# The last chunk of the experts' second product in plain float32

### What is the reference?

```python
def _L0_ffn_ref(x, keys, w1, b1, w2, b2, rw, rb):
    E, TOP_K = (16, 4)
    ...
    topv, topi = jax.lax.top_k(logits, TOP_K)
    w = jax.nn.softmax(topv, axis=-1)
    hidden = jax.nn.gelu(jnp.einsum('bld,efd->blef', x, w1) + b1, approximate=False)
    exp_out = jnp.einsum('blef,edf->bled', hidden, w2) + b2
    sel = jnp.take_along_axis(exp_out, topi[..., None], axis=2)
    return jnp.sum(w[..., None] * sel, axis=2)
x = x + _L0_ffn_ref(_layernorm(x, axis=-1), ...)    # x is (4, 512, 128), F is 512
```

### What was edited?

Of the second product's four chunks of 128 hidden values, the last is computed as one plain float32 matmul from the raw weights in the ring and the unsplit hidden values. So the second weight's high and low parts are made for three chunks (128x384), and of the second pair of hidden chunks only one is split (128x512). The ring slot and the unsplit hidden values are read by this product, so their reuse waits for the expert's output.

```diff
@@ -60,6 +60,7 @@
 W_COLS = FT * P
 EXPERTS_ALL = E0 + E1
 RING = 4
+SPLIT = (FT - 1) * P
 UNIT = H8 * KEYS
 GROUP = 4
 TOPK_STEPS = TOP1 // 8 // 2
@@ -407,6 +408,10 @@
         def raw(n, part):
             return ring[:, n % RING, part * W_COLS:(part + 1) * W_COLS]
 
+        def whole_hidden(e, f):
+            c = (e // THREADS % 2 * FT + f) * SEQ
+            return big[:, e % THREADS, c:c + SEQ]
+
         def bias1(e, f):
             a, w = SMALL["b1_0"]
             return sm[:, a + e * FT + f:a + e * FT + f + 1]
@@ -504,7 +509,7 @@
                         repack("X1", 1)
                     if n >= RING:
 
-                        sp.wait_ge(*after("w2 parts" if n - RING < E0 else "expert out", n - RING))
+                        sp.wait_ge(*after("expert out", n - RING))
                     sp.dma_start(ring[:, n % RING, :], experts[n]).then_inc(w_in[n % RING], 16)
                     if RING + THREADS <= n < E0 + RING:
                         gate_row_load(n - RING)
@@ -832,10 +837,13 @@
                             if f % 2 == 0:
                                 pe.wait_ge(*after("hidden parts", e, f // 2))
                             cols, own = slice(f * P, (f + 1) * P), slice(f * SEQ, (f + 1) * SEQ)
+                            if f == FT - 1:
+                                ins = nc.tensor.matmul(tb[:, s, :], raw(e, 1)[:, cols], whole_hidden(e, f),
+                                                       start=False, stop=True)
+                                continue
                             for n, (w, m) in enumerate(parts(w2h[:, e % 2, cols], w2l[:, e % 2, cols], hh[:, s, own],
                                                              hl[:, s, own])):
-                                ins = nc.tensor.matmul(tb[:, s, :], w, m, start=(f == n == 0),
-                                                       stop=(f == FT - 1 and n == 2))
+                                ins = nc.tensor.matmul(tb[:, s, :], w, m, start=(f == n == 0), stop=False)
                         ins.then_inc(*t.tick("expert out", e))
 
                     hidden(0, 0)
@@ -1203,7 +1211,8 @@
                     if n >= 2:
 
                         act.wait_ge(*(after("expert out", n - 2) if part else after("w1 used", n - 2)))
-                    nc.scalar.activation(high[:, n % 2, :], raw(n, part), ACT.Copy)\
+                    cols = slice(0, SPLIT if part else W_COLS)
+                    nc.scalar.activation(high[:, n % 2, cols], raw(n, part)[:, cols], ACT.Copy)\
                         .then_inc(*a.tick(f"w{part + 1} high", n))
 
                 def norm(st, s):
@@ -1309,7 +1318,8 @@
                             act.wait_ge(*after("hidden in", e, f))
                             if e >= 2 * THREADS:
 
-                                act.wait_ge(*after("hidden parts", e - 2 * THREADS, part))
+                                act.wait_ge(*after(*(("expert out", e - 2 * THREADS) if part else
+                                                     ("hidden parts", e - 2 * THREADS, part))))
                             nc.scalar.activation(big[:, s, (slot_ + f) * SEQ:(slot_ + f + 1) * SEQ], sc[:, s, f % 2, :],
                                                  ACT.Gelu, bias=bias1(e, f)).then_inc(*a.tick("hidden", e, f))
                             read(s, "ab"[f % 2], st, e, f)
@@ -1319,8 +1329,7 @@
 
                                 act.wait_ge(*after("expert out", e - THREADS))
                             act.wait_ge(*a.now())
-                            nc.scalar.activation(hh[:, s, 2 * SEQ:4 * SEQ],
-                                                 big[:, s, (slot_ + 2) * SEQ:(slot_ + 4) * SEQ], ACT.Copy)\
+                            nc.scalar.activation(hh[:, s, 2 * SEQ:3 * SEQ], whole_hidden(e, 2), ACT.Copy)\
                                 .then_inc(*a.tick("hidden high", e))
 
                     if s == 1:
@@ -1764,7 +1773,8 @@
                             in_parts(hh[:, p, own], hl[:, p, own], src, "hidden parts", e, part)
                         else:
                             dve.wait_ge(*after("hidden high", e))
-                            nc.vector.tensor_tensor(hl[:, p, own], src, exact(hh[:, p, own]), ALU.subtract)\
+                            own = slice(2 * SEQ, 3 * SEQ)
+                            nc.vector.tensor_tensor(hl[:, p, own], whole_hidden(e, 2), exact(hh[:, p, own]), ALU.subtract)\
                                 .then_inc(*v.tick("hidden parts", e, part))
 
                     total = yT[:, :, :].rearrange("p s q -> p (s q)")
@@ -2141,7 +2151,9 @@
 
                     high, low = ((w1h, w1l), (w2h, w2l))[part]
                     pool.wait_ge(*after(f"w{part + 1} high", n))
-                    nc.gpsimd.tensor_tensor(low[:, n % 2, :], raw(n, part), exact(high[:, n % 2, :]), ALU.subtract)\
+                    cols = slice(0, SPLIT if part else W_COLS)
+                    nc.gpsimd.tensor_tensor(low[:, n % 2, cols], raw(n, part)[:, cols], exact(high[:, n % 2, cols]),
+                                            ALU.subtract)\
                         .then_inc(*g.tick(f"w{part + 1} parts", n))
 
                 def router(st, s):
```

### Where does the old version spend its time?

How to read it: one execution, slowest core, us unless ns; L and a number is a source line. 1 busy time by engine, 2 the same in 40 slices (tenths; PEclk the granted TensorE clock), 3 DMA queues, 4 the chain that set the end, 5 groups by cost and what they waited for, 6 DMA issues and landing times.

```text
span 456.7 us, 6251 instructions; the slowest of 8 cores (451.5 to 456.7 us)
## 1 busy us (share of the span) xinstructions
PE 365.2 (80%) x1918; PEld 282.4 (62%) x1918; DVE 338.5 (74%) x1264; ACT 207.6 (45%) x459; POOL 191.3 (42%) x185
## 2 busy tenths in 40 slices
PE   6879979999999957794997995575455898697676
PEld 2569847888776634592676983463244687467556
DVE  5793457899999955936985727999999979448461
ACT  2445568777777702533531442333122576156022
POOL 4152402888999921421303100676638751000120
PEclk9999989898999976999998897557657999899796
DMA  8800324379555630000112000010000000000000
GB/s 210 283 1 1 91 43 119 90 171 265 145 132 125 146 81 0 0 1 1 47 49 91 1 0 2 23 33 1 1 1 1 1 2 1 1 0 1 1 0 13
DMA packets 11064, 24.86 MB, mean 54 GB/s; under 512 B 894, under 2 KB 5398, under 8 KB 10775
## 3 DMA queue, kind: packets, MB, share of 16 engines
q1 hardware_dynamic: 11011, 24.45, 20.2%
q10 hardware_dynamic: 20, 0.01, 0.0%
HBM read 23.35 MB, written 1.11 MB: 54 GB/s over the span
## 4 chain that ended last, share of the span: by engine, by line
PE 46%; DVE 28%; POOL 12%; ACT 6%; DMA 5%; issue 3%; SPq 0%; POOLq 0%; DVEq 0%; ACTq 0%
DVE selection L1608 8%; POOL w_low L2144 6%; PE scores L822 5%; PE result L697 5%; DVE m8b L1603 4%; PE scores L650 4%; PE turned L837 3%; PE result L880 3%; PE scores L861 3%; PE scores L999 3%; POOL yT L2171 3%; PE turned L670 2%; DVE probabilities L1626 2%; DMA expert_ring<-in_experts 2%; DVE mx L1624 2%
## 5 line engine op out<-in xcount | busy, mean ns | idle before, releaser
L2144 POOL TENSOR_TENSOR w_low<-expert_ring,w_high 128x512 fp32r<-128x512 f32 x32 | 55.0, 1738 | 28.8 <-ACT w_high L1206 28.8
L2073 POOL TENSOR_TENSOR rstd<-ve,minus_half 128x2 f32<-128x2 f32 (+1 forms) x16 | 10.7, 672 | 113.4 <-DVE ve L1540 113.4
L1313 ACT ACTIVATE big<-scores,small_weights 128x512 f32<-128x512 f32 x64 | 42.1, 682 | 21.5 <-PE scores L822 20.9
L1608 DVE MATCH_REPLACE8 selection<-m8b,selection 128x77 f32<-128x77 f32 x192 | 40.3, 228 | 0.0
L650 PE MATMUL scores<-keys_X_X,gate_rows 128*128 128x308 f32 x64 | 25.9, 541 | 17.2 <-ACT probabilities L1253 15.9
L2133 POOL TENSOR_TENSOR probabilities<-probabilities,rs 128x616 f32<-128x616 f32 (+1 forms) x20 | 22.1, 1112 | 39.8 <-DVE rs L1639 39.8
L670 PE MATMUL turned<-ident,probabilities 128*128 128x128 f32 (+2 forms) x130 | 22.9, 301 | 18.9 <-POOL probabilities L2115 7.3
L697 PE MATMUL result<-values_X_X,big 128*128 128x128 f32 x260 | 36.6, 293 | 0.7 <-ACT big L1244 0.7
L697 PEld LDWEIGHTS result<-values_X_X,big 128*128 128x128 f32 x260 | 34.9, 209 | 2.3 <-ACT big L1244 1.5
L1244 ACT ACTIVATE big<-turned 128x384 f32<-128x384 f32 (+2 forms) x40 | 20.2, 512 | 34.9 <-PE turned L670 34.9
L670 PEld LDWEIGHTS turned<-ident,probabilities 128*128 128x128 f32 (+2 forms) x130 | 15.7, 150 | 28.8 <-issue 18.6
(11 more groups left out here) (271 smaller groups left out, 922.3 us busy)
## 6 DMA issues: line engine op xcount, KB each, us to landing
expert_ring<-in_experts SPq DMA_DIRECT2D x24, 512.0 KB, 4.1
gate_rows<-gates_by_row SPq DMA_DIRECT2D x16, 256.0 KB, 5.9
head_weights<-in_heads SPq DMA_DIRECT2D x1, 2048.0 KB, 14.0
head_weights<-in_heads3F SPq DMA_DIRECT2D x1, 2048.0 KB, 12.7
small_weights<-in_small SPq DMA_DIRECT2D x1, 832.0 KB, 8.1
values_by_rows<-values_X_X SPq DMA_DIRECT2D x1, 616.0 KB
values_X_X<-values_by_rows SPq DMA_DIRECT2D x1, 576.0 KB
values_by_rows<-values_X_X SPq DMA_DIRECT2D x1, 308.0 KB
```

The costliest lines, as they stand in the source:

```text
L1313: nc.scalar.activation(big[:, s, (slot_ + f) * SEQ:(slot_ + f + 1) * SEQ], sc[:, s, f % 2, :], ACT.Gelu, bias=bias1(e, f)).then_inc(*a.tic ...
L1608: nc.vector.match_replace(work, m8[:, s, h, :], src, TAKEN).then_inc(*v.tick())
L2144: nc.gpsimd.tensor_tensor(low[:, n % 2, :], raw(n, part), exact(high[:, n % 2, :]), ALU.subtract)\
```

### What were the times without the change?

| | |
|---|---|
| time, median of 3 runs | 458.57 us |
| the profiled execution's own time | 458.42 us |
| span of the profile, slowest core | 456.7 us |
| busy: PE, DVE, ACT, POOL | 365.2, 338.5, 207.6, 191.3 us |
| 114 to 126 us, busy of 12: PE, DVE, ACT, POOL | 11.86, 11.93, 9.12, 11.71 us |
| granted TensorE clock, 114 to 126 us (78 to 90 us) | 0.96 (0.83) |
| `w_low` on POOL, 128x512, mean | 1738 ns |
| `hidden_low` L1767 on DVE, 128x1024, mean | 1923 ns |
| `hidden_high` L1322 on ACT, 128x1024, mean of 66 to 160 us | 1060 ns |
| fp32r product L837, 128x512, `hidden_low,w_high`, mean | 403 ns |
| plain float32 product L861, 128x512, median of one record, two records a product | 593 ns |

### What was predicted before the run?

The prediction took GpSimd to end last in the steady part of the first layer's experts. It summed delays of 7 + 4 + 5 us, less about 1 earned, to 15 us: 474 us, range 465 to 482.

### What happened to the run time?

Run time went up by 2.9%.

| | before | after |
|---|---|---|
| median time | 459.59 us | 472.67 us |
| ratio after / before, 95% interval | | 1.0289 (1.0233 to 1.0346) |
| profiled execution's own time, span of its slowest core | 458.42, 456.7 us | 473.21, 471.5 us |
| busy PE, DVE, ACT, POOL | 365.2, 338.5, 207.6, 191.3 us | 367.9, 319.1, 199.8, 173.4 us |
| first layer's experts on that core (the stage), from the split of the second half of x to the last addition | 106.6 us | 120.3 us |

The kernel is 13.1 us slower, although VectorE, ScalarE and GpSimd all have less to do. Nearly all of it arises in the first layer's experts: that stage is 13.7 us longer on the profiled core, and the span 14.8 us.

What follows compares the result with a forecast made beforehand.

Steps and rivals of the forecast that it cites:

- GpSimd paces the experts before: First layer's experts, steady part: GpSimd ends last, its two residuals and addition following without a gap, about 6.1 us an expert.
- Little of the 7 us is earned: First layer's experts: about 0.5 us over roughly 14 experts would give 7 us, but a 12 us two-expert loop prevents most.
- About 7 us at the start: First layer's start: load 6 leaves near 94 instead of 83.15, so its residual opens the next product some 7 us late.
- About 4 us behind the head weights: Load 9, queued behind the 2 MB of head weights, is issued one product later and costs about 4 us more.
- About 5 us at the end for the last gate row: Stage end: the last gate row is issued only after the last expert's output, landing in 5.9 us; about 5 us more.
- The plain float32 product costs TensorE about 0.2 us: Second product: three products of about 0.23 us each give way to one two-pass float32 product, about 0.2 us more.

### Why was the prediction right in its sum, and where its steps failed?

The main cause: each load into the ring of expert weights now waits for an expert's output, and SyncE issues in program order. So the load of expert 5 holds back the gates, the first gate rows and the repacking by 19 us, and the load of expert 9 leaves 11 us later, still behind the head weights. The kernel before with this late wait alone, and its old arithmetic, went from 106.5 to 117.7 us in the stage of the first layer's experts (median over cores with the usual clock); the whole change took it to 116.5. With the gates and rows issued ahead and the head weights later, the changed kernel took 98.5 us for the stage and 454.58 us in all, against 458.55 us for the kernel before on the same chip.

The forecast of 474 us met 472.67 us, but several of its terms missed. Their sizes below are those of the slowest core of each profile:

- **GpSimd paces the experts before: right.** Its two residuals and one addition took 6.17 us an expert without a gap, and 6.2 again when the old arithmetic ran with the reordered queue. VectorE was just as full there (31.83 of 32 us from 118 to 150 us).
- **"Little of the 7 us is earned", because load, copy, residual and products close a loop of 12 us for two experts: wrong.** Two experts took 11.3 us; nothing but TensorE was on the chain between the stops, at 5.67 us an expert. The gain was 0.5 us for each expert out of reach of a stop, 3.8 us in the profiled stage, and about 6 us between the two kernels that had the reordered queue.
- **About 7 us at the start, because the weights of expert 6 load late and their residual opens the next product late: 9.2 us, and by another wait.** The queue came out nearly as read (the repacking's last issue ended at 93.48, the load left at 95.50, forecast near 94), but this load did not hold TensorE, which was busy without a gap from 95.50 to 112.50. The gate rows in the same queue did: the gating of expert 0 waited 11.0 us for its row and kept a PSUM bank, where products are summed, from expert 2. Issuing the gates, the first rows and the repacking first took 7.9 us off the stage. The load waited itself for expert 2's output (95.47), so what it would have cost without the stop in front of it is not shown.
- **About 4 us behind the head weights: the mechanism was right, the size small.** The step from expert 6 to 7, which waits for the load of expert 9, took 13.0 us instead of 6.4 on the profiled core, 6.6 more; with the 2 MB of head weights issued after load 19 it took 5.7. As the Trainium skill has it (DMA: Bandwidth & Descriptors, Queues, rings and completion order), each DMA engine takes the descriptors of a ring in order. The trace agrees: the load left 4.8 us after the 2 MB and landed 11.0 us after its issue, against 4.0 us in the median, and 2.4 us behind the 2 MB. No run tells order from shared bandwidth.
- **About 5 us at the end for the last gate row: 1.7 us.** The wait for the row is there (3.89 us from its issue to its landing, with TensorE idle), but the kernel before already paid one: its last product ended at 163.05 us, its last row was issued at 160.34 and landed 5.90 us later, 3.2 us after the product. With each row issued ahead, the end of the stage shrank from 14.9 to 10.7 us. The forecast priced the new wait and did not subtract the old one.
- **The plain float32 product costs TensorE about 0.2 us: right.** It took 0.86 us, three split products 0.68. The profile has it as two records, so each of the forecast's two passes takes 0.43 us, about as long as two split products. The Trainium skill (FP8 and Floating Point Precision, TensorE Precision Notes) gives true float32 four passes; with 0.227 us for one fp32r product an estimate is 0.91 us. The trace's 0.86 us is close.

Two stops that were larger (2 + 3 us) were balanced by an end that was smaller (3 us) and a gain that was earned after all (3 us). That the sum came within 2 us is luck in this part; that the late wait and SyncE's queue behind it would cost more than the arithmetic earns is not.

### What carries over to other kernels?

When a buffer is released later, look first at the queue that refills it: every transfer behind that wait in program order inherits it, also those that have nothing to do with the buffer. Price a new wait against the one that stands in the same place already. Where a change lightens the engines and the kernel is slower all the same, keep the arithmetic and reorder the issues: here the same change gained about 1% (ratio 0.9878, 0.9771 to 0.9984) once gate rows and repacking no longer stood behind the loads, nor the head weights ahead of them.

### What did the hardware show that was not expected?

- A stop costs more than its idle time. After TensorE had been idle for 7.0 of the 9.8 us from 80.0 to 89.8, its next nine products took 4.21 us instead of 2.04, since the granted clock was 0.54 from 89.8 to 95.5, mostly its 1.2 GHz level, and 1.00 (2.4 GHz) from 95.5 on. Of the 9.8 us by which the step from expert 1 to 2 exceeded the usual 5.67, 7.0 were idle and 2.8 were this slow restart (4.21 - 2.04 and 1.46 - 0.86). The windows of the trace (us, busy us of PE, PEld, DVE, ACT, POOL with counts, granted clock, DMA share, GB/s):

```profile
89.80:95.50 5.70, 5.70 (x12) 4.00 (x13) 5.08 (x4) 0.00 (x0) 5.53 (x4) 0.54 0.54 158
95.50:112.50 17.00, 17.00 (x70) 12.96 (x69) 12.76 (x13) 11.77 (x20) 9.68 (x7) 1.00 0.53 145
```
- The low clock came to neighbouring pairs of cores. With the head weights moved, cores 2 to 5 of the profiled execution had a mean clock of 0.826 to 0.837 and cores 0, 1, 6 and 7 had 0.878 to 0.895, and the stage took 119.7 to 123.7 us on the first and 110.5 to 113.1 us on the others. Whether the kernel draws the low clock is not shown.
- GpSimd's residuals fell by more than their size: the mean over both weights went from 1738 to 1280 ns, by 26%, though only one of the two lost a quarter of its columns. In the stage the one that kept its 128x512 fell from 1805 to 1351 ns. In the kernel before, the same 128x512 residual took between 1.27 and 2.28 us, and 1.98 us each where VectorE was full (3.95 us for two). The Trainium skill (GPSIMD Engine Reference, Specifications) says that GpSimd shares its SBUF interfaces with VectorE and contends with its operations on two SBUF inputs. The traces agree: in the kernel before, the residual at 74.63 us met none of VectorE's subtractions and took 1.29 us, though a rounding copy ran beside half of it, and the one at 153.75 us met a subtraction for half of its time and took 2.28 us. No run separated it.
